# Expert products in four 64x64 tiles, with the second product's lower rows one unit behind

**Profile.** One profiled execution on the slowest core, in us unless ns is written; L12 is line 12 of the kernel. 1 busy time (PEld: TensorE's weight loads), 2 busy tenths in 40 slices (PEclk: granted clock), 3 DMA queues, 4 the chain that ended last, 5 costly groups with the idle time before them and its releaser, 6 DMA issues.

```text
span 342.9 us, 7539 instructions
## 1 busy us (share of the span) xinstructions
PE 295.4 (86%) x2868; PEld 153.3 (45%) x2868; DVE 233.0 (68%) x726; ACT 207.5 (61%) x299; POOL 147.5 (43%) x124
## 2 busy tenths in 40 slices
PE   0557414997999998999999998999999999999992
PEld 0536313653445553555455544545455444444431
DVE  5998575848987879988947567658574846551423
ACT  1263443764777697667676895576657666666550
POOL 4460504244648134753473145614731582441143
PEclk9999655998999999999999999999999999999996
DMA  3960000036008200550145011901370146109011
GB/s 80 227 139 2 2 0 0 4 96 155 2 4 201 50 2 31 129 124 2 32 121 130 3 32 47 203 3 32 85 169 0 32 102 149 32 4 242 5 33 31
DMA packets 17308, 23.44 MB, mean 68 GB/s; under 512 B 4836, under 2 KB 12664, under 8 KB 17272
## 3 DMA queue, kind: packets, MB, share of 16 engines
q1 hardware_dynamic: 16504, 22.87, 28.3%
q10 hardware_dynamic: 768, 0.09, 0.2%
HBM read 20.59 MB, written 2.36 MB: 67 GB/s over the span
## 4 chain that ended last, share of the span: by engine, by line
PE 63%; DVE 5%; issue 4%; POOL 2%; ACT 2%; POOLq 1%; DVEq 0%; ACTq 0%
PE bank L780 27%; PE bank L794 26%; PE bank L736 2%; PE bank L715 2%; POOL acc L393 2%; PE bank L664 1%; PE bank L690 1%; DVE wy L1145 1%; PE bank L750 1%; PE bank L810 1%; ACT L498 1%; PE bank L758 1%; ACT h L574 1%; DVE idx L1103 1%; DVE out_s L1163 1%
## 5 line engine op out<-in xcount | busy, mean ns | idle before, releaser
L574 ACT ACTIVATE h<-bank,b_c 128x1024 f32<-128x1024 f32 x128 | 142.6, 1117 | 77.1 <-PE bank L780 76.4
L794 PE MATMUL bank<-h,w_s 128*64 128x512 f32 x512 | 130.6, 592 | 1.4 <-DVE acc L1145 1.4
L393 POOL TENSOR_TENSOR acc<-acc,wy 128x512 f32<-128x512 f32 x48 | 62.6, 1304 | 136.5 <-DVE wy L1145 136.5
L780 PE MATMUL bank<-xt,w_hi 128*64 128x512 f16 x512 | 99.3, 384 | 0.0
L780 PE MATMUL bank<-xt,w_lo 128*64 128x512 f16 x512 | 98.8, 382 | 0.0
L1145 DVE SCALAR_TENSOR_TENSOR wy<-bank,b_c,wdb 128x512 f32<-128x512 f32 x48 | 35.9, 748 | 40.1 <-PE bank L794 40.0
L794 PEld LDWEIGHTS bank<-h,w_s 128*64 128x64 f32 x512 | 36.1, 137 | 26.2 <-issue 2.4
L780 PEld LDWEIGHTS bank<-xt,w_lo 128*64 128x64 f16 x512 | 29.4, 111 | 36.6 <-issue 23.2
L780 PEld LDWEIGHTS bank<-xt,w_hi 128*64 128x64 f16 x512 | 29.4, 111 | 35.9 <-issue 21.2
L900 DVE BATCH_NORM_STATS2 st<-x 128x6 f32<-128x64 f32 x128 | 17.7, 211 | 6.0 <-POOL x L378 5.0
L357 POOL TENSOR_TENSOR x<-x,bw 128x512 f32<-128x512 f32 x8 | 11.4, 1440 | 20.4 <-DVE xc L922 18.3
(11 more groups left out here) (134 smaller groups left out, 440.7 us busy)
## 6 DMA issues: line engine op xcount, KB each, us to landing
wdb<-wd_rows SPq DMA_DIRECT2D x64, 256.0 KB, 5.6
out_dram<-out_s SPq DMA_DIRECT2D x8, 256.0 KB, 2.3
w<-in_L_ffn_W_dram SPq DMA_DIRECT2D x2, 512.0 KB, 6.4
x<-in_x_dram SPq DMA_DIRECT2D x2, 256.0 KB, 3.5
x<-in_x_dram SPq DMA_DIRECT2D x1, 512.0 KB, 3.7
w_s<-in_L_ffn_W_dram SPq DMA_DIRECT2D x1, 512.0 KB, 6.7
wd_rows<-wdt SPq DMA_DIRECT2D x8, 32.0 KB, 1.8
w_vbd<-in_L_conv_W_in_dram ACTq DMA_DIRECT2D x2, 36.0 KB, 3.1
```

The costliest lines, as they stand in the source:

```text
L393: pool.tensor_tensor(to, to, wy[unit % WBUFS][:, :], ALU.add).then_inc(S["acc_added"], 1)
L574: act.activation(h32[n % BUFS][:, :], z_p[n % 2][:, :], ACT.Gelu, bias=b_c[:, block:block + 1], scale=1.0 / WSCALE).then_inc(S["h_ready"], 1)
L780: ins = pe.matmul(z_p[n % 2][rows, 512 * k:512 * k + 512], w[:, cols], xt[g % 2][:, 512 * k:512 * k + 512], start=(w is w1_hi), stop=(w is ...
L794: ins = pe.matmul(y_p[half][side * C:(side + 1) * C, :], w2_s[:, hidden_block(n), :], h32[n % BUFS][:, half * HALF:(half + 1) * HALF], sta ...
```

**Timings so far.**

| what | value |
|---|---|
| time, median of 3 runs | 343.33 us (342.57 to 343.72) |
| the profiled execution's own time | 344.82 us |
| its span | 342.9 us |
| PE busy | 295.4 us (86%) |
| DVE busy | 233.0 us (68%) |
| ACT busy | 207.5 us (61%) |
| POOL busy | 147.5 us (43%) |
| chain that ended last: first product (L780) | 27% |
| chain that ended last: second product (L794) | 26% |

**Reference program.**

```python
x = x + conv(_ln_c(x), ...)
t = _to_tokens(x)
xf = _ln_t(t)
top_w, top_i = top_k(xf @ Wg + bg, 2)
w_dense = sum(one_hot(top_i, E) * softmax(top_w)[..., None], axis=1)
for e in range(8):
    h = gelu(xf @ W1[e] + b1[e])              # 64 -> 256
    out = out + w_dense[:, e:e+1] * (h @ W2[e] + b2[e])   # 256 -> 64
t = t + out
```

**Change tried.** The transposed input `xt` now holds the first 512 tokens on partitions 0 to 63 and the other 512 on partitions 64 to 127, the high half in columns 0 to 511 and the low half in columns 512 to 1023. A first product is three rounds (high x high, low x high, high x low) of four matmuls, each with 64 rows of contraction, 64 columns of weights and 512 tokens; the low x low term is not computed. The second product runs by units (two experts, one half of the tokens): the upper 64 rows of a unit's contraction together with the lower 64 rows of the unit before. Two first products stand together, then the small jobs of two steps, then one unit's second product. The gate logits use a weight matrix with zeros off two diagonal blocks. `h` has 10 buffers, and the loops of DVE and POOL follow two steps later.

```diff
-BUFS = 8
+BUFS = 10
...
-                    for rows in SIDES:
-                        ins = pe.transpose(xt_p[rows, t * P:(t + 1) * P], xs[:, t, rows], ident16[:, :])
+                    for part, cols in enumerate(SIDES):
+                        to = part * HALF + t % HT * P
+                        ins = pe.transpose(xt_p[SIDES[t // HT], to:to + P], xs[:, t, cols], ident16[:, :])
...
-                for k in range(GT // 512):
-                    for w in (w1_hi, w1_lo):
-                        for side in range(2):
-                            rows = slice(side * C, (side + 1) * C)
-                            cols = slice(block * P + side * C, block * P + (side + 1) * C)
-                            ins = pe.matmul(z_p[n % 2][rows, 512 * k:512 * k + 512], w[:, cols],
-                                            xt[g % 2][:, 512 * k:512 * k + 512], start=(w is w1_hi),
-                                            stop=(w is w1_lo))
+                for part, w in ((0, w1_hi), (1, w1_hi), (0, w1_lo)):
+                    for side in range(2):
+                        cols = slice(block * P + side * C, block * P + (side + 1) * C)
+                        for k, rows in enumerate(SIDES):
+                            ins = pe.matmul(z_p[n % 2][SIDES[side], HALF * k:HALF * (k + 1)], w[rows, cols],
+                                            xt[g % 2][rows, HALF * part:HALF * (part + 1)],
+                                            start=(part == 0 and w is w1_hi), stop=(w is w1_lo))
                 ins.then_inc(S["z_psum"], 1)
...
-            def second_piece(q):
...
+            def second_product(unit):
+                now, last = unit < UNITS // 2 * GROUPS, unit - 1
+                if now:
+                    pe.wait_ge(S["h_ready"], 4 * (unit // 2) + 4)
+                    if unit >= 2:
+                        pe.wait_ge(S["weighed"], unit - 1)
+                if last >= 0:
+                    pe.wait_ge(y_upper, unit)
+                for cc in range(2):
+                    for side in range(2):
+                        for at, rows in ((unit, SIDES[0]), (last, SIDES[1])):
+                            if at < 0 or at == UNITS // 2 * GROUPS:
+                                continue
+                            n, half = 4 * (at // 2) + 2 * cc + side, at % 2
+                            ins = pe.matmul(y_p[half][SIDES[side], :], w2_s[rows, hidden_block(n), :],
+                                            h32[n % BUFS][rows, half * HALF:(half + 1) * HALF],
+                                            start=(cc == 0 and at == unit), stop=(cc == 1 and at == last),
+                                            skip_group_check=True)
+                            if at == last and side == 1:
+                                ins.then_inc(S["y_piece"], 1)
+                            if at == unit and side == 1 and cc == 1:
+                                ins.then_inc(y_upper, 1)
...
-            for n in range(GROUPS * UNITS + LAG):
+            for n in range(GROUPS * UNITS + LAG + 2):
                 g, c = n // UNITS, n % UNITS
-                if n < GROUPS * UNITS:
+                if n % 2 == 0 and n < GROUPS * UNITS:
                     first_product(n)
-                if n == LAG + 2:
-                    pe.wait_ge(S["wdt_sbuf"], 1)
-                if n >= LAG:
-                    second_piece(n - LAG)
+                    first_product(n + 1)
...
+                if n == LAG + 3:
+                    pe.wait_ge(S["wdt_sbuf"], 1)
+                if n % 2 == 1 and n >= LAG:
+                    second_product((n - LAG) // 2)
```

More of the change, by code:

```diff
@@ L89, in build @@
         bg_b = sb("bg_b", [P, EXPERTS])
-        wg2 = sb("wg2", [P, EXPERTS])
+        wg2 = sb("wg2", [P, 2 * EXPERTS])
         w1_2 = sb("w1_2", [P, EXPERTS * HIDDEN])
@@ L96, in build @@
         w1_lo = sb("w1_lo", [P, EXPERTS * HIDDEN], F16)
-        wg_hi = sb("wg_hi", [P, EXPERTS], F16)
-        wg_lo = sb("wg_lo", [P, EXPERTS], F16)
+        wg_hi = sb("wg_hi", [P, 2 * EXPERTS], F16)
+        wg_lo = sb("wg_lo", [P, 2 * EXPERTS], F16)
         wc_pad = sb("wc_pad", [C, IMAGES, P])
@@ L188, in build @@
         conv_loaded, ffn_loaded = sem("conv_loaded"), sem("ffn_loaded")
-        wc_zero, consts, ident_zero, ident_ready = (
-            sem("wc_zero"), sem("consts"), sem("ident_zero"), sem("ident_ready"))
+        wg_zero, wc_zero, consts, ident_zero, ident_ready = (
+            sem("wg_zero"), sem("wc_zero"), sem("consts"), sem("ident_zero"), sem("ident_ready"))
         ident16_ready = sem("ident16_ready")
         wd_stored = sem("wd_stored")
+        y_upper = sem("y_upper")
         wd_spread = [sem(f"wd_spread{p}") for p in range(PAIRS)]
@@ L298, in _ @@
             load_x(2)
+            sp.wait_ge(wg_zero, 1)
             for half in range(2):
                 rows = slice(half * C, (half + 1) * C)
-                sp.dma_start(wg2[rows, :], Wg).then_inc(ffn_loaded, 16)
+                sp.dma_start(wg2[rows, half * EXPERTS:(half + 1) * EXPERTS], Wg).then_inc(ffn_loaded, 16)
                 sp.dma_start(w1_2[rows, :].rearrange("p (e h) -> p e h", e=EXPERTS),
@@ L334, in _ @@
             pool.memset(ident[:, :], 0.0).then_inc(ident_zero, 1)
+            pool.memset(wg2[:, :], 0.0).then_inc(wg_zero, 1)
             pool.memset(ones[:, :], 1.0).then_inc(consts, 1)
@@ L412, in _ @@
                 g, c = n // UNITS, n % UNITS
-                unit = n - LAG - 3
+                unit = n - LAG - 5
                 if unit >= 0 and unit % 2 == 0 and unit // 2 % 8 >= 2 and unit // 2 < 8 * GROUPS:
@@ L755, in logits @@
                 pe.wait_ge(S["xt_sbuf"], g + 1)
[L756 to L759, removed]
+                gates = gate_bank(g)[:, 0:TILES * EXPERTS].rearrange("p (s t e) -> p s t e", s=2, t=HT)
+                for t in range(HT):
+                    for part, w in ((0, wg_hi), (0, wg_lo), (1, wg_hi)):
+                        at = part * HALF + t * P
+                        ins = pe.matmul(gates[:, :, t, :], xt[g % 2][:, at:at + P],
+                                        w[:, :].rearrange("p (s e) -> p s e", s=2), start=(t == 0 and part == 0 and w is wg_hi),
+                                        stop=True, skip_group_check=True)
                 ins.then_inc(S["logits_psum"], 1)
@@ L783, in first_product @@
-                ins.then_inc(S["z_psum"], 1)
-            def second_piece(q):
[L787 to L796, removed]
+                for part, w in ((0, w1_hi), (1, w1_hi), (0, w1_lo)):
[5 more added lines that the diff above has]
+                                            start=(part == 0 and w is w1_hi), stop=(w is w1_lo))
@@ L1197, in _ @@
             split_inputs(4)
-            for n in range(GROUPS * UNITS + LAG + 2):
+            for n in range(GROUPS * UNITS + LAG + 4):
                 g, c = n // UNITS, n % UNITS
-                unit = n - LAG - 2
+                unit = n - LAG - 4
                 if g + 1 < GROUPS and c == 8:
```

**Effect.** New time over old: 1.0733, so slower.

The changed kernel takes 368.59 us (366.15 to 370.66, 4 runs) against 343.52 us: a ratio of 1.0733, 95% interval 1.0655 to 1.081. It is slower by 25 us. The profiled execution took 366.15 us, with a span of 364.0 us. The two profiled executions lie only 21 us apart: this one is the fastest of its four, and that of the kernel before (344.82 us) is slower than its timed ones.

The account below looks back on a forecast made before the run. TensorE was taken to bound the steady loop, with VectorE nearly full in early groups. From 343.3 us: products -27.5, transposes +3, tile switches +5, end +2, waits +7, about 333 us; range 319 to 347.

Parts of the forecast that it names:

- What the products take: TensorE: first product 0.645 us instead of 0.86, 27.5 us saved over 128; second product 1.72 us per unit, no gain.
- The single wait: Job reading VectorE's split constant waits some 1.7 us: weighing, adding and splitting take about 3 us against 1.29 us on TensorE.
- The turned gate weights: Gate weights turned late in a group: the job on them waits about 1 us, like the one reading the split.
- The sum of the waits: All TensorE waits beyond those of before, put at 7 us in all.
- The two waits that it had itself priced: Per group: some 1.7 us for VectorE's split constant and about 1 us for gate weights turned late.
- The bank of the second product: Result bank must be weighed (0.75 us) between adjacent second-product phases, with only 1.29 us of first products plus small jobs between.
- The way to a slower time that the forecast named: VectorE late for its bank in nearly every early and middle pair: waits 24 us, time 350 us; slower by over 0.3%: 0.21.
- Switches of the tile shape: TensorE changing between tile shapes around the small jobs, estimated to cost 5 us.
- The transposes and the end: Input transposes no longer alternate column halves, 3 us; two more steps of lag at the end, 2 us.
- Little to save in the early groups: Early groups can save little, as VectorE is nearly full there: busy 31.97 of 37 us.

**Why the prediction was wrong.**

The prediction was 333 us with a range of 319 to 347; the measured time is 368.59 us. The main cause is the order of the work: the small jobs now stand directly behind two first products, and wait there for other engines, 33.4 us more than before. With the new order alone and the old tiles, the kernel took 369.02 us, as much as with the whole change; with the second product moved ahead of the small jobs in the changed kernel it took 353.1 us.

- **What the products take: right.** One first product was put at 0.645 us in place of 0.86, if four tiles run at once; the trace has 0.65. The second product was put at 1.72 us per unit, without gain; the trace has 1.72 to 1.77.
- **The single wait: right, its size partly by luck.** The job that reads the split constant was said to wait 1.7 us, since a chain of 3 us stands against 1.29 us on TensorE; the trace has 1.77 us. The chain took 3.2 us, as the split took 1.27 us instead of 0.96 while a GpSimd operation overlapped it; the pair of first products in front of it took 1.41 us instead of 1.29, as the tile shape changes behind it. The two misses nearly cancel. The turned gate weights were put at 1 us; the trace has 1.1 to 1.2 us in most groups.
- **The sum of the waits: wrong, and this is the step that failed.** The forecast put all new waits at 7 us; they came to 33.4 us. The two waits that it had itself priced, 2.7 us in a group, make over 16 us in the six groups that have both; the runs show 17.8 us more than before in these two. To these come jobs of the same kind that it did not look for: what waits for ScalarE's copies (3.9 us), for the residual (3.8 us), for the split input (2.4 us), and 5.3 us whose releaser the profile does not name, but which end 0.1 to 0.2 us after a copy of ScalarE. Every job in the phase had to be held against the new, shorter lead, and multiplied by the number of groups.
- **The bank of the second product: named first among the waits, and hardly met.** The forecast, whose largest item was waits, began with a result bank that VectorE must weigh between two second products. In the changed kernel the second product waited 1.9 us for a weighing, all at the end. TensorE was held up elsewhere. When the small jobs no longer waited (second product ahead of them), this hand-over did appear: 15.3 of the 16.3 us for which the second product stood still ended 0.1 us after a weighing, for which VectorE was late: twice it had waited for ScalarE's table loads, twice it had the next group's normalization to do first. So it is the next limit, not the one that was met. The way to a slower time that the forecast named, VectorE late for its bank, was not the one that happened.
- **Switches of the tile shape: right in kind, somewhat small.** 5 us were forecast, about 8.5 us are read from the rows (0.12 and 0.05 us in 50 pairs), of which the kernel before had some 2 us already. The Trainium skill, TensorEngine Tiling (Array Packing), Key Properties, says that a change of the tiling mode drains TensorE. The trace agrees in so far as a switch costs time: a pair of first products takes 1.41 us with differently tiled jobs behind it and 1.29 us without, while in the same order with the old tiles it took 1.73 us with or without jobs of its own shape behind it, and 1.83 us before jobs of another; with four tiles in the first product alone and the old order, the two switches of a step took 0.27 us and the kernel 349.31 us.
- **The transposes and the end.** 3 us were forecast for the transposes and 3 us measured. The end was put at 2 us; it grew by 5.2 us (17.5 against 12.3 us after the last first product), 1.9 us of it waits for the weighing.
- **Little to save in the early groups: right in direction, far too mild.** The second to fourth group lost about 5 us each. In a stretch of an early group (139 to 176 us) TensorE stood idle for 5.65 us while VectorE was busy for only 26.26 of 37 us, so it is single waits, and not a full VectorE, that set the time there. The last group, with hardly any small jobs that could wait, did gain 3.4 us, an eighth of the 27.5 us forecast for the products.

What stays open: whether four tiles would win once both kinds of wait are gone. No run here has neither.

**What to carry to other kernels.**

When phases of a tuned pipeline are merged or moved, list each job that stands behind the moved work, and ask how long its input chain on the other engines is and how much work of its own engine now covers it; then multiply each shortfall by its count, as here 1 to 2 us a piece made 33 us. Work that looks like pure load on the critical engine, here the second product between the first product and the small jobs, can be the lead that hides the other engines' latency. A smaller tile that has to alternate with another shape has two switches to pay for: here 0.27 us against 0.215 us saved.

**What the runs showed of the hardware.**

Four 64x64 tiles with 64 rows of contraction ran fully at once, in float16 (0.215 us for four matmuls of 512 columns) and in float32 (1.72 us for eight), with two row tiles writing to the same partitions in different banks. A stall of TensorE can cost more than itself: with the second product ahead of the small jobs, TensorE did nothing for 3.3 us at a granted clock of 1.00, and in the 3 us behind that the mean clock was 0.57, mostly the lower of its two levels (1.2 GHz instead of 2.4); a second product of 1.82 us took 3.25. In the changed kernel a wait of 2.25 us was followed by a full clock (1.00), while with the constant moved, after an equal wait, it was 0.56. What decides between the two, no run here shows. The changed kernel's four executions spread over 4.5 us, the slower ones at the lower mean clock (0.945 and 0.946 against 0.955 and 0.959).

VectorE's split of 128x768 values, two inputs from the on-chip memory, took 1.27 us instead of 0.96 in the five groups in which GpSimd raised 128x8 values to a power at the same time, and the GpSimd operation 2.36 us instead of 1.64; with VectorE's list exchanged, so that they no longer overlap, both were back at 0.96 and 1.64 us.
